# Second expert layer: accumulating scatters into the output rows in place of a store and a gather

## The edit

In the second expert layer the buffer rows become 196 wide: beside its 192 values each carries its token's number (put there once by an iota) and its router weight. Unused rows are filled with a number outside the output. `yd` of the second layer and its zero fill go. The common expert's sum `h` is stored to the output before the experts; each expert's rows are multiplied by the weight that came with them (the bias by a multiplication of its own, ahead of time), and GpSimd adds them to the output rows in DRAM by an indirect DMA with an addition, which leaves out numbers beyond the last token. The first layer keeps its store and gather. The functions for further rounds change in the same way.

```diff
@@ -52,6 +52,8 @@
 SCALE1 = float(HD) ** -0.125
 RING = 4
 CHOICES = (EXPERTS, EXPERTS + 1)
+WIDTH = (D, D + 4)
+NOWHERE = 1 << 20
 
 Unit = namedtuple("Unit", "index load gated start width chunks steps first")
 
@@ -132,12 +134,13 @@
             place[0] = offset + -(-width // 32) * 32
             return nc.alloc_sbuf_tensor_at(name, shape, dt, offset=offset)
 
-        xd = [nc.dram_tensor(f"xd{r}", (CHOICES[r] * ROWS[r], D), F32, kind="Internal").ap() for r in range(2)]
-        yd = [nc.dram_tensor(f"yd{r}", (CHOICES[r] * ROWS[r], D), F32, kind="Internal").ap() for r in range(2)]
+        xd = [nc.dram_tensor(f"xd{r}", (CHOICES[r] * ROWS[r], WIDTH[r]), F32, kind="Internal").ap() for r in range(2)]
+        yd = nc.dram_tensor("yd", (CHOICES[0] * ROWS[0], D), F32, kind="Internal").ap()
 
         h = sb("h", [TT, NT, D])
         x0 = sb("x0", [TT, NT, D])
-        xn = sb("xn", [TT, NT, D])
+        xn_all = sb("xn", [TT, NT, WIDTH[1]])
+        xn = xn_all[:, :, 0:D]
         xt = sb("xt", [128, 2, TX])
         ring = sb("ring", [128, RING, LEN_S])
         row_sb = sb("row_sb", [TT, 5, D])
@@ -195,6 +198,7 @@
         row_inv = sb("row_inv", [TT, 2, D])
         row_least = sb("row_least", [TT, 2, D])
         zero_rows = sb("zero_rows", [128, 1, 9 * D])
+        empty_rows = sb("empty_rows", [128, 1, 5 * WIDTH[1]])
         shared_base = place[0]
 
 
...
@@ -287,6 +292,17 @@
 
         def product_bank(p):
             return 0 if p in (3, 5) else 4
+
+        def token_rows_of(a, r):
+
+
+            return a[0:ST[r], 0:STILES[r] * WIDTH[r]].rearrange("p (i d) -> p i d", d=WIDTH[r])
+
+        def number_of(a):
+            return a[0:ST[1], D:D + 1].bitcast(I32)
+
+        def weight_of(a):
+            return a[0:ST[1], D + 1:D + 2]
 
         def acc(t):
 
...
@@ -385,14 +402,16 @@
                     sp.wait_ge(down_done, LAST_UNIT[n - RING] + 1)
                 sp.dma_start(ring[:, slot_of(n), 0:width], src).then_inc(w_in[slot_of(n)], 16)
 
-            def zero_fill(a):
-
-
+            def fill(a, rows_):
+
+
+                width = a.shape[1]
                 parts = 128 if a.shape[0] % 128 == 0 else 64
                 n = a.shape[0] // parts
-                q = max(i for i in range(1, 10) if n % i == 0)
+                q = max(i for i in range(1, rows_.shape[2] // width + 1) if n % i == 0)
                 sp.dma_start(a.rearrange("(p i q) d -> p i (q d)", p=parts, q=q),
-                             zero_rows[0:parts, :, 0:q * D].to_broadcast([parts, n // q, q * D])).then_inc(zero_stored, 16)
+                             rows_[0:parts, :, 0:q * width].to_broadcast([parts, n // q, q * width]))\
+                  .then_inc(zero_stored, 16)
 
             sp.wait_ge(proj_in, 16)
             sp.wait_ge(rows_in, 16)
@@ -405,30 +424,28 @@
                          moe_b2.rearrange("e d -> (e d)").partition_broadcast(128)).then_inc(b2_in, 16)
             load(2)
             sp.wait_ge(zeroed, 1)
-            zero_fill(xd[0])
-            zero_fill(yd[0])
+            fill(xd[0], zero_rows)
+            fill(yd, zero_rows)
             load(3)
-            zero_fill(xd[1])
-            zero_fill(yd[1])
+            fill(xd[1], empty_rows)
             sp.wait_ge(attended, 2)
-            sp.wait_ge(zero_stored, 64)
+            sp.wait_ge(zero_stored, 48)
             sp.dma_start(row_raw[:, :, :, :].rearrange("p a b d -> p (a b d)"),
                          a1_row.rearrange("a b d -> (a b d)").partition_broadcast(TT)).then_inc(a1bn_in, 16)
 
             def rows_at(a, r, row):
-                return a[r][row:row + CAP[r], :].rearrange("(i p) d -> p i d", p=ST[r])
+                return a[row:row + CAP[r], :].rearrange("(i p) d -> p i d", p=ST[r])
 
             def token_rows(r, k):
-                sp.dma_start(xe[0:ST[r], k, 0:STILES[r], :],
-                             rows_at(xd, r, (k + r) * ROWS[r])).then_inc(xe_in[k], 16)
+                sp.dma_start(token_rows_of(xe[:, k, :], r), rows_at(xd[r], r, (k + r) * ROWS[r])).then_inc(xe_in[k], 16)
 
             def expert(r, k):
                 n = ROUTED[r][k].load + RING
                 if n < LOADS:
                     load(n)
-                sp.wait_ge(ye_ready, EXPERTS * r + k + 1)
-                sp.dma_start(rows_at(yd, r, (k + r) * ROWS[r]),
-                             ysb[0:ST[r], k % 2, 0:STILES[r], :]).then_inc(stored_y[r][k % 2], 16)
+                if r == 0:
+                    sp.wait_ge(ye_ready, k + 1)
+                    sp.dma_start(rows_at(yd, 0, k * ROWS[0]), ysb[0:ST[0], k % 2, 0:STILES[0], :]).then_inc(stored_y[k % 2], 16)
 
             def further_load(r, q, k):
                 x = further[r]
...
@@ -457,23 +475,22 @@
             for k in range(EXPERTS):
                 expert(0, k)
             for b in range(2):
-                sp.wait_ge(stored_y[0][b], 16 * EXPERTS // 2)
+                sp.wait_ge(stored_y[b], 16 * EXPERTS // 2)
             further_rounds(sp, 0, count_of_rounds(sp, 0), further_load)
             sp.sem_inc(y_stored, 1)
             load(14)
             experts(1)
             load(15)
-            for k in range(EXPERTS):
-                expert(1, k)
-            for b in range(2):
-                sp.wait_ge(stored_y[1][b], 16 * EXPERTS // 2)
-            further_rounds(sp, 1, count_of_rounds(sp, 1), further_load)
-            sp.sem_inc(y_stored, 1)
             for t in range(NT):
                 n = rows_of(t)
                 sp.wait_ge(y_out, t + 1)
                 sp.dma_start(out[t * TT:t * TT + n, :], h[0:n, t, :]).then_inc(stored, 16)
+            for k in range(EXPERTS):
+                expert(1, k)
             sp.wait_ge(stored, 16 * NT)
+            for b in range(2):
+                sp.wait_ge(scattered[b], 16 * EXPERTS // 2)
+            further_rounds(sp, 1, count_of_rounds(sp, 1), further_load)
 
 
         @block.gpsimd
@@ -507,6 +524,8 @@
                                    pattern=[[-TOKENS, GROUP], [0, TOKENS]], channel_multiplier=1))
             g.affine_select(out=same, in_=same, compare_op=ALU.is_ge, fill=0.0, base=TOKENS - 1,
                             pattern=[[TOKENS, GROUP], [0, TOKENS]], channel_multiplier=-1)
+            c.link(g.memset(xn_all[:, :, D:], 0.0))
+            g.iota(xn_all[:, :, D:D + 1].bitcast(I32), pattern=[[TT, NT], [0, 1]], base=0, channel_multiplier=1)
             g.iota(expert_id[:, :], pattern=[[1, 10]], base=0, channel_multiplier=0,
                    allow_small_or_imprecise_dtypes=True)
             for r in range(2):
@@ -515,6 +534,8 @@
             g.tensor_copy(ident_b[:, :], ident[:, :]).then_inc(const, 1)
 
             g.memset(by_group[:, :, :, :], 0.0).then_inc(grouped, 1)
+            c.link(g.memset(empty_rows[:, :, :], 0.0))
+            g.memset(empty_rows[:, 0, :].bitcast(I32).rearrange("p (q d) -> p q d", d=WIDTH[1])[:, :, D:D + 1], NOWHERE)
             g.memset(zero_rows[:, :, :], 0.0).then_inc(zeroed, 1)
 
             pool.wait_ge(tile_norm, NT)
@@ -536,19 +557,33 @@
             def dispatch(r):
 
                 pool.wait_ge(slots_ready, r + 1)
-                pool.wait_ge(zero_stored, 64)
+                pool.wait_ge(zero_stored, 48)
                 for j in range(2 - r):
                     for t in range(NT):
                         g.indirect_dma_start(out=xd[r][:, :], out_offset=places(r, j, t),
-                                             in_=xn[0:rows_of(t), t, :], in_offset=None).then_inc(dispatched[r], 16)
-
-            def collect(r):
-
-                pool.wait_ge(y_stored, r + 1)
+                                             in_=xn_all[0:rows_of(t), t, 0:WIDTH[r]],
+                                             in_offset=None).then_inc(dispatched[r], 16)
+
+            def collect():
+
+                pool.wait_ge(y_stored, 1)
                 for t in range(NT):
-                    for j in range(2 - r):
+                    for j in range(2):
                         g.indirect_dma_start(out=yg[0:rows_of(t), j, t, :], out_offset=None,
-                                             in_=yd[r][:, :], in_offset=places(r, j, t)).then_inc(collected[r][t], 16)
+                                             in_=yd[:, :], in_offset=places(0, j, t)).then_inc(collected[t], 16)
+
+            def add_to_tokens(rows_, numbers):
+
+
+                return g.indirect_dma_start(out=out[:, :], out_offset=bass.IndirectOffsetOnAxis(ap=numbers, axis=0),
+                                            in_=rows_, in_offset=None, bounds_check=T - 1, oob_is_err=False,
+                                            compute_op=ALU.add)
+
+            def further_unit(r, q, k):
+                x = further[1]
+                pool.wait_ge(x["outputs"], q * EXPERTS + k + 1)
+                pool.sem_inc(x["sent"], 1)
+                add_to_tokens(ysb[0:ST[1], 0, 0, :], number_of(xfar)).then_inc(x["stored"], 16)
 
             dispatch(0)
             pool.wait_ge(bn_inv, 1)
@@ -558,9 +593,14 @@
```

(72 more changed lines are left out.)

## What the kernel has to compute

```python
def _L1_ffn_ref(x, Ws, bs, W1, b1, W2, b2):
    xt = x.reshape(-1, d)
    route_prob = jax.nn.softmax(xt @ Ws + bs, axis=-1)
    p = jnp.max(route_prob, axis=-1)
    routes = jnp.argmax(route_prob, axis=-1)
    h = jax.nn.gelu(jnp.einsum('td,edf->tef', xt, W1) + b1, approximate=False)
    out = jnp.einsum('tef,efd->ted', h, W2) + b2
    common = out[:, 0, :]
    sel = jnp.take_along_axis(out, routes[:, None, None], axis=1)[:, 0, :]
    scaling = (p / jax.lax.stop_gradient(p))[:, None]
    pe = p[:, None]
    final = jnp.where((routes == 0)[:, None], common * scaling, pe * sel + (1.0 - pe) * common)
    return final.reshape(B, S, d)
...
h = h + _L1_ffn_ref(_layernorm(h, axis=-1), L1_ffn_Ws, L1_ffn_bs, L1_ffn_W1, L1_ffn_b1, L1_ffn_W2, L1_ffn_b2)
```

## The kernel as it stood

| what | value |
|---|---|
| median of 3 runs | 371.38 us (370.22 to 373.23) |
| the profiled execution's own time | 372.61 us |
| its span | 370.8 us |
| TensorE busy | 328.4 us, 89% of the span |
| VectorE busy | 136.1 us, 37% |
| ScalarE busy | 82.9 us, 22% |
| GpSimd busy | 58.4 us, 16% |
| mean granted clock | 0.946 |
| HBM read, written | 38.48 MB, 20.15 MB |

### Its profile

The page is one execution under the profiler, slowest core; times in us unless marked ns, Lnnn a source line. Parts: engine busy times, 40 slices in busy tenths (PEclk is TensorE's granted clock), DMA queues, the critical chain, the costliest instruction groups (busy, mean ns, idle before and its releaser), DMA issues.

```text
span 370.8 us, 6371 instructions
## 1 busy us (share of the span) xinstructions
PE 328.4 (89%) x2656; PEld 279.4 (75%) x2656; DVE 136.1 (37%) x398; ACT 82.9 (22%) x185; POOL 58.4 (16%) x79
## 2 busy tenths in 40 slices
PE   8998988796999989999999899589689799999930
PEld 8986667575875979999999777566578569799930
DVE  0187466914363131151111113456762643311102
ACT  1023532451232011111111123010001450233310
POOL 7327000000027200041000017200000006000023
PEclk9999999999889999999999999989857989999995
DMA  7599999951502452555553332030000001668212
GB/s 226 161 419 378 420 426 414 425 227 59 193 8 60 130 194 82 185 194 191 193 194 141 140 137 68 21 127 4 0 2 0 1 2 45 214 191 285 101 32 81
DMA packets 15730, 59.06 MB, mean 159 GB/s; under 512 B 2970, under 2 KB 8488, under 8 KB 13142
## 3 DMA queue, kind: packets, MB, share of 16 engines
q1 hardware_dynamic: 12910, 55.41, 40.6%
q0 software_dynamic: 1920, 2.53, 2.6%
q10 hardware_dynamic: 872, 0.73, 0.7%
HBM read 38.48 MB, written 20.15 MB: 158 GB/s over the span
## 4 chain that ended last, share of the span: by engine, by line
PE 29%; issue 29%; DMA 19%; DVE 8%; POOL 7%; SPq 6%; ACT 1%; POOLq 0%; ACTq 0%; DVEq 0%
DMA yd<-zero_rows 11%; PE PS L766 7%; PE PS L764 7%; PE PS L798 7%; SPq L394 5%; DMA row_sb<-in_rows 4%; POOL yg L550 4%; PE PS L571 2%; DMA row_raw<-in_a_row 2%; DMA yg<-yd,slot 2%; POOL xd L542 2%; PE PS L1024 1%; PE PS L995 1%; DVE am L1643 1%; DVE stats L1246 1%
## 5 line engine op out<-in xcount | busy, mean ns | idle before, releaser
L798 PE MATMUL PS<-ring,hid 128*119 128x192 f32 (+3 forms) x528 | 93.3, 335 | 0.0
L798 PEld LDWEIGHTS PS<-ring,hid 128*119 128x119 f32 (+3 forms) x528 | 83.8, 172 | 6.4 <-issue 1.0
L1444 DVE SCALAR_TENSOR_TENSOR hid<-PS,act_out 128x480 f32<-128x480 f32 (+2 forms) x34 | 20.1, 591 | 68.2 <-ACT act_out L1130 68.2
L542 POOL DMA_INDIRECT xd<-xn,slot x15 | 16.7, 1113 | 149.8 <-DVE slot L1524 145.9
L764 PE MATMUL PS<-xg,ring 128*128 128x160 f32 (+2 forms) x288 | 35.6, 292 | 1.8 <-DVE xg L1538 1.8
L764 PE MATMUL PS<-xt,ring 128*128 128x238 f32 (+3 forms) x144 | 33.2, 419 | 2.4 <-ACT ysb L1153 1.1
L1130 ACT ACTIVATE act_out<-PS 128x480 f32<-128x480 f32 (+2 forms) x34 | 17.7, 520 | 77.2 <-PE PS L766 77.2
L764 PEld LDWEIGHTS PS<-xg,ring 128*128 128x128 f32 (+1 forms) x288 | 32.5, 190 | 2.6 <-DVE xg L1538 2.6
L766 PE MATMUL PS<-xt,ring 64*128 64x238 f32 (+3 forms) x144 | 33.8, 435 | 0.0
L550 POOL DMA_INDIRECT yg<-yd,slot x15 | 16.7, 1114 | 101.8 <-SPq L462 52.1
L1138 ACT ACTIVATE hid<-PS,ring 128x128 f32<-128x128 f32 (+2 forms) x72 | 23.5, 413 | 40.3 <-PE PS L766 40.3
(11 more groups left out here) (198 smaller groups left out, 357.1 us busy)
## 6 DMA issues: line engine op xcount, KB each, us to landing
ring<-in_sw SPq DMA_DIRECT2D x10, 1728.0 KB, 7.3
ring<-in_ge SPq DMA_DIRECT2D x10, 1155.0 KB, 5.5
xd<-zero_rows SPq DMA_DIRECT2D x1, 4320.0 KB, 44.0
yd<-zero_rows SPq DMA_DIRECT2D x1, 4320.0 KB, 41.3
xd<-zero_rows SPq DMA_DIRECT2D x1, 3840.0 KB, 25.6
yd<-zero_rows SPq DMA_DIRECT2D x1, 3840.0 KB, 34.1
patch_sb<-in_patches SPq DMA_DIRECT2D x6, 297.5 KB, 9.6
xe<-xd SPq DMA_DIRECT2D x8, 120.0 KB, 2.7
```

The costliest lines, as they stand in the source:

```text
L542: g.indirect_dma_start(out=xd[r][:, :], out_offset=places(r, j, t), in_=xn[0:rows_of(t), t, :], in_offset=None).then_inc(dispatched[r], 16)
L798: last = mm(out_ap, hid[:, hb, i, at:at + n], w[:, base + i * D:base + (i + 1) * D], start=start and i == 0, stop=i == FC - 1, skip_group_ ...
L1444: v.scalar_tensor_tensor(out=hid[:, u.index % 2, c_:c_ + u.chunks, 0:width], in0=chunk2(PS[:, UPB[pair], 0:u.chunks * width], width), scal ...
```

## On the chip

New time over old: 0.9622, so faster.

The changed kernel takes 357.72 us (median of 4 runs, 357.33 to 359.19) against 371.73 us (370.22 to 373.23, 4 runs, three of which are those of the table above) for the kernel before: a ratio of 0.9622, 95% interval 0.9575 to 0.9668. The profiled execution took 357.4 us with a span of 355.6 us; before, the span was 370.8 us.

What follows compares the result with a forecast made beforehand. The prediction took the kernel to be bound at its end by a serial exchange. It summed 371.4 - 10.0 (tail) - 3.4 (front) + 0.2 (wider rows) to about 358 us, range 354 to 363.

Steps and rivals of the forecast that it cites:

- The term of the tail: Behind the last expert's result: one accumulating scatter replaces a store, five gathers, five combines and five output stores; 10 us off.
- the start: At the end of the kernel: GpSimd starts about 0.3 us after its releaser, the last expert's result.
- the close: At the end of the kernel, behind the last scatter: the closing waits, sized at 0.3 us.
- The 4 us: Last scatter's issue to landing: 3.0 us for a plain scatter plus an estimated 1 us for reading its target.
- The second cause: At the front: without one fill, row_raw lands before the first down product is complete; TensorE's 3.4 us wait goes.
- A premise of the front: The zero fill that goes has 3840 KB, some 9 us at 420 GB/s, so row_raw lands near 79 to 80.
- The small costs: Weight columns, weighted biases and early output stores go into idle time or slack; wider rows add perhaps 0.2 us.
- the wider rows: In the dispatch: rows of 784 B instead of 768 B add perhaps 0.2 us.
- The weighted biases: In the experts: they go into idle time between experts, counted among the small costs.
- the early output stores: Before the experts: they go behind a load that has slack, counted among the small costs.
- The other seven scatters: In the second expert layer: all scatters but the last hide under later experts, 4.7 us apart.
- the way to a slower kernel: Accumulating scatters over 7 us each pace the experts and queue behind the last; end near 378; slower 0.03.

## Looking back

### Why the prediction was right in its total, and where its terms missed

The forecast was 358 us with a range of 354 to 363, and the kernel takes 357.72 us. Both causes that it named are the causes, but two of its terms were wrong in opposite directions, and a third part of the gain was not foreseen at all. That the total came out within 0.3 us is partly luck.

**The main cause is the shorter tail.** The forecast said that a store, five gathers, five combines and five output stores behind the last expert's result are replaced by one accumulating scatter. The traces show 14.6 us from that result to the end before and 5.9 us after: 8.7 us. The kernel before with only its early load moved keeps 14.6 us; the changed kernel with the removed fill put back has 5.8 us. The tail goes with the scatters alone.

**The term of the tail was too large by 1.3 us.** It said 10 us, from 0.3 us until GpSimd starts, 4 us until the scatter has landed and 0.3 us to close. Measured in the changed kernel: 0.84 us until the last scatter starts (350.55 - 349.71), 3.4 us until it has landed (at 353.95), and about 1.6 us from there to the end at 355.6. So the scatter was overestimated by 0.6 us, the start underestimated by 0.5 and the close by 1.3. The 4 us were 3.0 us for a plain scatter and 1 us for the addition, for which no row stood. With the addition taken out of the scatters the last one lands after 2.2 us, so the addition costs 1.2 us of landing, and 1.55 instead of 0.97 us of GpSimd. The Trainium skill, page "DMA: Bandwidth & Descriptors", section "Anatomy of one DMA — SWDGE (gpsimd) path", gives a fixed 2.0 us plus bytes over 436 GB/s, from which 2.2 us is an estimate for 96 KB. The last two plain scatters agree with it (2.1 and 2.2 us); the last two accumulating ones took 3.1 and 3.4 us, longer than that. The close is not the reading of the count of further rounds: with that moved ahead of the last waits the tail stayed at 5.9 us. What it consists of stays open. In the kernel before, 2.4 us lie between the last combine and the end, and how much of that is store and how much close was not measured.

**The second cause, the front, was right, and its term too small.** The forecast said that the constants of the third layer wait for all zero fills, that VectorE waits for them before adding the MLP's result, and that dropping a fill lets them land before the first down product (the MLP's second set of matmuls) is complete, for 3.4 us. The load is issued at 70.10 us instead of 79.79 and has landed by 78.47; TensorE's wait of 3.43 us is gone. Two runs isolate it. With the load merely issued without waiting for the fills, all bytes unchanged, the kernel before fell from 372.54 to 366.47 us (ratio 0.9849, 0.9787 to 0.9911), and VectorE had its data at 84.95 us. With the fill and the wait for it put back, the changed kernel took 364.86 us instead of 357.72 (ratios to the kernel before of 0.9804 and 0.9622); their profiled executions differ by 5.0 us of span. The bytes need not go: it is enough that the load lands in time.

The missed part is the clock. In both profiles with the wait (the kernel before and the changed one with the fill put back) the 12 products behind it (after the turn of `xn`, its transposition on TensorE) take 3.72 and 3.40 us, and the mean granted clock is 0.57 (from 91 to 95 us in the one, from 92 to 96 us in the other). With the change, and in the kernel before with only its load early, they take 2.12 us at 1.00. The Trainium skill, page "TensorE: Matmul & The Clock Gate", section "Part 1: The HAM clock gate", tells of two levels, 1.2 and 2.4 GHz, the lower one when the engine has been idle; these windows agree. Between the start of the down products and the next step lie 15.7 us before (79.50 to 95.19) and 10.4 us after (80.00 to 90.36). Of these 5.3 us the wait is 3.4 and the slower turn and products behind it 1.9, of which the forecast had nothing. With the downs beginning 0.5 us later, the front gives 4.8 us.

**A premise of the front was misread.** The forecast said that the fill which goes has 3840 KB. It has 4320 KB: the 3840 KB fills are those of the first layer and are still there. At the same 420 GB/s this moved the issue by 9.7 us instead of some 9, and changed nothing in the outcome, since the data is needed only at about 84 us.

**Between the front and the tail there are 1.7 us that neither term explains.** The shift of 4.8 us at 90 us is still 4.8 us at 241 us and has become 6.5 us at the last expert's result. The trace places it: it is 4.4 us where the third layer's last projection starts (280.20 against 275.83 us), as in between the changed kernel is for once the slower one (4.95 us from the turn at 236.60 us to the next step, against 4.29 us from 241.40 us before). It then grows to 7.0 us by the last up products of the common expert (304.93 against 297.96) and falls to 6.5 us in the wait for the first expert's rows. From 280 us on, matmuls of equal shape run slower in the kernel before. Its TensorE rows, then those of the changed kernel, then those of the changed kernel with plain scatters (the addition taken out):

```profile
280.20 3.06 PE L995 MATMUL PS<-a_main,xt 128*119 128x192 f32 x10 [0.46 <-ACT xt L1221]
...
299.17 1.94 PE L766 MATMUL PS<-xt,ring 128*128 128x306 f32 x4
300.90 2.25 PE L764 MATMUL PS<-xt,ring 128*128 128x306 f32 x4
```

```profile
275.83 1.89 PE L1035 MATMUL PS<-a_main,xt 128*119 128x192 f32 x10 [0.46 <-ACT xt L1261]
...
293.63 1.30 PE L806 MATMUL PS<-xt,ring 128*128 128x306 f32 x4
294.76 1.19 PE L804 MATMUL PS<-xt,ring 128*128 128x306 f32 x4
```

```profile
274.83 3.11 PE L1034 MATMUL PS<-a_main,xt 128*119 128x192 f32 x10 [0.46 <-ACT xt L1260]
...
293.84 1.88 PE L805 MATMUL PS<-xt,ring 128*128 128x306 f32 x4
295.51 2.25 PE L803 MATMUL PS<-xt,ring 128*128 128x306 f32 x4
```

Over the 4 us from the start of the slow rows the granted clock is 0.67 (from 280 us) and 0.59 (from 299 us) in the kernel before, and 0.66 and 0.59 at the same places with plain scatters; in the changed kernel it is 1.00 at both. Ahead of the second place TensorE had hardly been idle: from 290 to 300 us it was busy for 9.07 us in the kernel before. The slow rows are absent from the changed kernel with the fill put back (1.89, 1.30 and 1.19 us), which has the late load, and from the kernel before with only its load early (1.89, 1.30 and 1.20 us), which has the old tail; the kernel with plain scatters, which has them, has both parts. So either part can stand without them, and both together do not keep them away. They are worth 2.6 us in these two places. Why the clock falls there in some executions was not tried, and as each kernel was profiled once, it isn't shown whether the change makes it rarer.

**The small costs were small.** The forecast gave 0.2 us to the wider rows. TensorE waits 0.49 us for the first expert's rows, and it waited 0.21 us with the old rows and the same early front, so 0.3 us. The weighted biases (0.32 us each) and the early output stores cost TensorE nothing: an expert takes 4.7 us in both kernels.

**The other seven scatters hide, but the last but one only just.** The forecast had them 4.7 us apart. The last two results are only 1.95 us apart (347.34 and 349.29), and a scatter holds GpSimd for 1.55 us with 0.40 us to the next. The last one did not queue even so: it starts 0.84 us after its result, as the one before it does, and with plain scatters, where GpSimd had been idle for 0.97 us, it was 0.86 us. The eight took 3.1 to 6.2 us from issue to landing, so the way to a slower kernel that the forecast named, over 7 us each, did not come about.

Added up, the forecast had 10.0 + 3.4 - 0.2 = 13.2 us; the medians show 14.0 us, and the spans of the two profiled executions 15.2 us, of which the tail is 8.7, the shift at the front 4.8 and the later differences of the clock, less the wait for the first rows, 1.7.

### What to carry to other kernels

When results go out through a store and a gather at the end, count everything serial behind the last result: here 14.6 us, of which one accumulating scatter per expert left 5.9 us, because all but the last were hidden under later work. When a buffer goes, look at what waited for its initialisation: the 4320 KB fill was itself off the path, but a small load behind it held up VectorE and then TensorE, and issuing that load without the wait was alone worth 1.5% (0.9 to 2.1%). Price a wait of TensorE with the slower matmuls behind it, here 3.4 us and 1.9 us.

### What was not expected of the hardware

An indirect DMA of 128 rows of 768 B keeps GpSimd busy for 1.55 us with the addition and 0.97 us without it, both with bounds on the row numbers. The last two of the eight, issued when the weight loads were over, land 3.1 and 3.4 us after the start of their issue with the addition, and 2.1 and 2.2 us without it. The three accumulating ones issued between 325 and 335 us, while the DMA engines moved some 240 to 260 GB/s, took 4.9 to 6.2 us. With these scatters GpSimd starts about 0.85 us after the result that it waited for, where the first dispatch scatter, without bounds, started after 0.3 us. Whether the bounds, the longer row list or row numbers read from within the rows are behind that was not tried. In the kernel before, the last fill lands at about 79.8 us, and the load of 892.5 KB issued then has landed by 87.95 us. Issued at 68.75 us, with the fills still under way in the same queue, it had landed only by 84.95 us: 11.0 us of earlier issue brought the data 3.0 us earlier.
